# DLRM tower: low parts on VectorE alone, one product and one sum a tile, and a quarter of three tiles summed by TensorE

**Trace summary.** The page is one execution under the profiler, slowest core; times in us unless marked ns, Lnnn a source line. Parts: engine busy times, 40 slices in busy tenths (PEclk is TensorE's granted clock), DMA queues, the critical chain, the costliest instruction groups (busy, mean ns, idle before and its releaser), DMA issues.

```text
span 381.9 us, 8468 instructions
## 1 busy us (share of the span) xinstructions
PE 307.7 (81%) x3599; PEld 285.1 (75%) x3599; DVE 353.9 (93%) x233; ACT 261.1 (68%) x283; POOL 263.0 (69%) x276
## 2 busy tenths in 40 slices
PE   0664996658399959996899779994999499989786
PEld 0334996658398949895899679894989499977685
DVE  4248999999999999999999999999999999999992
ACT  2444676989678989598969986998879811212221
POOL 5777877777777777777777777777777777773000
PEclk9997898969699988999699969997899979999899
DMA  7962803101311013010311030011110100110000
GB/s 179 276 174 76 273 11 112 8 8 9 109 10 8 8 20 101 6 12 7 113 9 9 7 112 8 10 8 7 9 9 8 8 8 9 10 9 4 0 2 2
DMA packets 17519, 16.89 MB, mean 44 GB/s; under 512 B 9964, under 2 KB 15196, under 8 KB 17482
## 3 DMA queue, kind: packets, MB, share of 16 engines
q1 hardware_dynamic: 8499, 14.04, 12.0%
q0 software_dynamic: 8704, 2.25, 7.6%
q10 hardware_dynamic: 279, 0.07, 0.1%
HBM read 16.27 MB, written 0.07 MB: 43 GB/s over the span
## 4 chain that ended last, share of the span: by engine, by line
DVE 67%; issue 20%; PE 8%; ACT 2%; DMA 1%; SPq 0%; DVEq 0%
DVE z L574 33%; DVE prod L561 17%; DVE emb L536 6%; DVE picked L525 4%; DVE hot L509 2%; DVE parts L491 1%; PE mlp_ps L759 1%; DVE prod L566 1%; PE mlp_ps L660 1%; PE emb_ps L660 1%; PE emb_ps L703 1%; ACT parts L381 1%; DMA ids_all<-ids 1%; ACT parts L377 1%; DVE mlp_ps L487 1%
## 5 line engine op out<-in xcount | busy, mean ns | idle before, releaser
L291 POOL DMA_INDIRECT emb<-table,ids_all x255 | 245.4, 962 | 77.8 <-issue 77.4
L681 PE MATMUL late_ps<-parts,hot 125*128 125x160 bf16 x1920 | 141.1, 237 | 4.8 <-DVE hot L509 4.8
L681 PEld LDWEIGHTS late_ps<-parts,hot 125*128 125x128 bf16 x1920 | 138.5, 100 | 5.1 <-DVE hot L509 4.9
L574 DVE TENSOR_REDUCE z<-prod 128x256 f32<-128x4096 f32 (+3 forms) x33 | 133.5, 4087 | 0.0
L561 DVE TENSOR_TENSOR prod<-emb_ps,emb 128x4096 f32<-128x4096 f32 (+3 forms) x33 | 129.6, 3966 | 1.5
L302 ACT ACTIVATE hot<-wide,const 125x1024 bf16<-125x1024 f16 (+2 forms) x90 | 107.3, 1229 | 0.0
L311 ACT ACTIVATE hot<-hot,const 125x2048 bf16<-125x2048 bf16 (+2 forms) x57 | 99.9, 1774 | 0.1
L681 PE MATMUL rows_ps<-parts,hot 125*128 125x64 bf16 (+1 forms) x1056 | 50.4, 224 | 32.3 <-DVE picked L525 32.2
L681 PEld LDWEIGHTS rows_ps<-parts,hot 125*128 125x128 bf16 x1056 | 48.3, 116 | 35.3 <-issue 35.2
L759 PE MATMUL mlp_ps<-zT,w_sb 128*128 128x256 f32 (+1 forms) x256 | 55.2, 376 | 1.4 <-ACT zT L338 1.4
L759 PEld LDWEIGHTS mlp_ps<-zT,w_sb 128*128 128x128 f32 x256 | 47.2, 198 | 7.3 <-ACT zT L338 1.8
(11 more groups left out here) (64 smaller groups left out, 142.2 us busy)
## 6 DMA issues: line engine op xcount, KB each, us to landing
wide<-numbers_dram SPq DMA_DIRECT2D x8, 960.0 KB
emb<-table,ids_all POOLq DMA_INDIRECT x255
prod<-tables SPq DMA_DIRECT2D x4, 700.0 KB
w_sb<-w SPq DMA_DIRECT2D x1, 1024.0 KB, 5.5
w_sb<-w SPq DMA_DIRECT2D x1, 512.0 KB, 6.5
w_sb<-tables SPq DMA_DIRECT2D x1, 350.0 KB
h<-tables SPq DMA_DIRECT2D x1, 336.0 KB
prod<-tables SPq DMA_DIRECT2D x4, 81.2 KB
```

The lines of the kernel that those rows point to most:

```text
L291: nc.gpsimd.indirect_dma_start(emb[:, s, f * D:(f + 1) * D], None, gathered_tables[f - LOOKED], bass.IndirectOffsetOnAxis(ap=at, axis=0)). ...
L574: nc.vector.reduce_sum(z[:, s, first:end], prod_flat[:, first * D:end * D].rearrange("p (q d) -> p q d", d=D), AX_X).then_inc(reduced, 1)
L681: last = nc.tensor.matmul(rows_of(n, f), hot[n][0:k.rows, half % 2, a, f * HALF + i * P:f * HALF + (i + 1) * P], parts[n][0:k.rows, part, ...
```

**Starting point.**

| | us |
|---|---|
| median of 3 runs (381.89 to 384.63) | 383.03 |
| the profiled execution / its span | 383.68 / 381.9 |
| VectorE busy | 353.9 (93%) |
| TensorE matmul busy | 307.7 (81%) |
| ScalarE busy | 261.1 (68%) |
| GpSimd busy | 263.0 (69%) |
| VectorE: sums over d (L574), 33 instructions | 133.5 |
| VectorE: large products (L561), 33 instructions | 129.6 |
| GpSimd: gathers (L291, later tiles), 255 instructions; idle before them | 245.4; 77.8 |
| idle of VectorE before the third part's split (starts at 16.12), ended by ScalarE | 5.13 |
| granted clock of TensorE from 30 to 40 us / 40 to 52 / 337 to 357 / 357 to 382 | 0.70 / 0.96 / 1.00 / 0.93 |

**Task.**

```python
e = jnp.stack([tbl_f[ids[:, f]] for f in range(32)], axis=1)        # 2048 x 32 x 16, float32
z = jnp.sum(e[:, row, :] * e[:, col, :], axis=2)                    # all pairs row < col: 2048 x 496
h = jnp.concatenate([z, dense_ctx], axis=1)                         # 2048 x 512
h = jnp.maximum(h @ W_top1 + b_top1, 0.0)                           # 512
h = jnp.maximum(h @ W_top2 + b_top2, 0.0)                           # 256
y = h @ W_top3                                                      # 2048 x 1
```

**Modification.** TensorE no longer computes what is left of the first four units of the tables (`left`) and ScalarE no longer copies it (`low`): VectorE subtracts all ten low parts. The identity is loaded with the weights. ScalarE makes all ten blocks of the last kind for the second half, where VectorE made four. Each tile but the last has one large product and one sum over d instead of two of each. In tiles 0, 1 and 14 VectorE sums three quarters, and TensorE sums the first quarter in 16 accumulated matmuls that read the products with d innermost; VectorE's next product waits for that. At the end the four transposes go to one bank, and the order of ScalarE and TensorE is changed.

```diff
-PIECES = 2
+PE_TILES = (0, 1, 14)
+
 QUARTERS = 4
-
-PE_UNITS = 4
-
-EARLY_BLOCKS = 4
...
-        end_zT_ps = [emb_ps[:, 0, 0:P], mlp_ps[:, 0, 0:P], mlp_ps[:, 1, 0:P], emb_ps[:, 1, 0:P]]
+        end_zT_ps = [emb_ps[:, 0, q * P:(q + 1) * P] for q in range(QUARTERS)]
...
-            sp.dma_start(ident[:, :], identity).then_inc(ident_loaded, 16)
...
-                    pool.wait_ge(multiplied, PIECES * (tile - SLOTS + 1))
+                    pool.wait_ge(multiplied, tile - SLOTS + 1)
...
-                act.wait_ge(dist_made[n], (k.outer * (half - 1) - EARLY_BLOCKS if n == LAST else k.outer * (half - 2))
-                            + lot.stop)
+                act.wait_ge(dist_made[n], k.outer * (half - (1 if n == LAST else 2)) + lot.stop)
...
-            def low(u):
-                act.wait_ge(left_made, u + 1)
-                nc.scalar.copy(part_of(u, 2), split_ps(u)).then_inc(low_copied, 1)
-
             act.wait_ge(numbers_made, 1)
             act.dma_start(numbers_dram, numbers).then_inc(numbers_stored, 16)
             for u in range(len(units)):
-                late = u and units[u][0] != units[u - 1][0]
-                if not late:
-                    high(u)
-                if 2 <= u < PE_UNITS + 2:
-                    low(u - 2)
-                if u:
-                    middle(u - 1)
-                if late:
-
-                    high(u)
-            middle(len(units) - 1)
-
-
-            ONE = [i for i, (step, n, at) in enumerate(STEPS) if n == LAST and (
-                at if step == "distance" else at.start) >= EARLY_BLOCKS]
-            for i in ONE[0:2]:
-                hot_steps(1, i, i + 1)
+                high(u)
+                middle(u)
+
+
+            ONE = sum(n == LAST for _, n, _ in STEPS)
+            hot_steps(1, 0, 3)
             spread(0)
-            for i in ONE[2:]:
-                hot_steps(1, i, i + 1)
+            hot_steps(1, 3, 9)
             spread(1)
+            hot_steps(1, 9, ONE)
...
-                    layers_end(t // 2)
+                    copy_end_sums(0)
+                    for m in range(K3):
+                        second_relu(t // 2, m)
+                    copy_end_sums(1)
+                    copy_y(t // 2)
...
-            for q in range(QUARTERS):
+            for q in range(2, QUARTERS):
...
-                    dve.wait_ge(middle_made, u - 1)
-                    dve.wait_ge(*low_of(u - 2))
+                    dve.wait_ge(low_made, u - 1)
...
-                    if u > PE_UNITS:
+                    if u:
                         low(u - 1)
-                    if u == KINDS:
+                    if u == KINDS + 1:
                         first_one_hots(0, range(LAST))
-                    if u == KINDS + 2:
+                    if u == KINDS + 3:
...
+            def wait_for_pe(tile):
+                if tile in PE_TILES:
+
+                    dve.wait_ge(d_summed, PE_TILES.index(tile) + 1)
+
             def pairs(tile):
                 dve.wait_ge(emb_ready, 2 * (tile + 1))
                 if tile:
 
-                    dve.wait_ge(reduced, PIECES * tile)
-                for piece in range(PIECES):
-                    multiply(tile, PIECE[piece], 2 * piece)
+                    dve.wait_ge(reduced, tile)
+                wait_for_pe(tile - 1)
+                multiply(tile, sum(QUARTER, []), 0)
                 if tile < LAST_TILE:
                     select(tile + 1)
                 if tile >= SUM_SLOTS:
 
                     dve.wait_ge(transposed, tile - SUM_SLOTS + 1)
-                for piece in range(PIECES):
-                    dve.wait_ge(multiplied, PIECES * tile + piece + 1)
-                    reduce(tile, 2 * piece, 2)
+                dve.wait_ge(multiplied, tile + 1)
+                first = 1 if tile in PE_TILES else 0
+                reduce(tile, first, QUARTERS - first)
...
-            first_one_hots(1, [LAST], EARLY_BLOCKS)
...
-            def split_and_look_up():
-
-                for u in range(PE_UNITS):
-                    left(u)
-                look_up(0)
-
-            def summed(out_ps, q):
-
-                planes = prod[:, q, :].rearrange("p (d q) -> p d q", d=D)
+            def summed(out_ps, planes):
+
                 for d in range(D):
                     last = nc.tensor.matmul(out_ps, planes[:, d, :], ident[:, :], start=(d == 0), stop=(d == D - 1))
                 return last
@@ -708,26 +664,30 @@
                                         start=True, stop=True, is_transpose=True)
 
             def transpose(tile):
-                pe.wait_ge(reduced, PIECES * (tile + 1))
+                pe.wait_ge(reduced, tile + 1)
                 pe.wait_ge(dense_loaded[tile % SUM_SLOTS], 16 * (tile // SUM_SLOTS + 1))
                 pe.wait_ge(zT_copied, tile)
                 if tile % 2 == 0 and tile >= 2:
 
                     pe.wait_ge(h1_relu, K2 * (tile // 2 - 1) + 3)
-                for c in range(K1):
+                for c in range(1 if tile in PE_TILES else 0, K1):
                     last = turned(zT_ps[:, c, :], tile, c)
                 last.then_inc(transposed, 1)
 
+            def sum_first_quarter(tile):
+                pe.wait_ge(multiplied, tile + 1)
+                pe.wait_ge(zT_copied, tile)
+                summed(zT_ps[:, 0, :], prod[:, 0, :].rearrange("p (q d) -> p d q", d=D)).then_inc(d_summed, 1)
+
             def end_transpose(q):
-                before = PIECES * LAST_TILE
+                before = LAST_TILE
                 if q == 0:
 
                     pe.wait_ge(multiplied, before + 1)
-                    last = summed(end_zT_ps[q], q)
+                    last = summed(end_zT_ps[q], prod[:, q, :].rearrange("p (d q) -> p d q", d=D))
                 else:
-                    if q == 2:
-
-                        pe.wait_ge(y_copied, len(TURNS) - 1)
+
+                    pe.wait_ge(end_copied, q)
...
-            pe.wait_ge(ident_loaded, 16)
-            pe.wait_ge(minus_made, 1)
-            split_and_look_up()
+            look_up(0)
             look_up(1)
             pe.wait_ge(weights_loaded, 16 * WEIGHTS)
             for t in range(LAST_TILE + 1):
                 if t:
                     transpose(t - 1)
+                if t < 2 and t in PE_TILES:
+                    sum_first_quarter(t)
                 if t + 2 <= LAST_TILE:
                     look_up(t + 2)
                 if t >= 2 and t % 2 == 0:
@@ -820,15 +780,19 @@
                     if t == LAST_TILE - 1:
                         second_layer(t // 2 - 1, t)
                         output(t // 2 - 1)
+                        if t in PE_TILES:
+                            sum_first_quarter(t)
                 elif 3 <= t < LAST_TILE:
                     second_layer(t // 2 - 1, t)
                     output(t // 2 - 1)
             first_layer(len(TURNS) - 2)
             end_transpose(0)
             second_layer(len(TURNS) - 2, LAST_TILE)
+            end_transpose(1)
             output(len(TURNS) - 2)
             end_first_layer(0)
-            for q in range(1, QUARTERS):
+            end_first_layer(1)
+            for q in range(2, QUARTERS):
                 end_transpose(q)
                 end_first_layer(q)
             last_second_layer()
```

More of the change, by code:

```diff
@@ L52, in dlrm_tower @@
     IOTA = consts.shape[1] - max(k.inner for k in kinds)
-    WEIGHTS = 5
+    WEIGHTS = 6
     assert K1 == QUARTERS and K2 == 4 and K3 == 2 and PAIRS + ND == K1 * P and F * QUARTERS == P
@@ L61, in dlrm_tower @@
     QUARTER = [list(range(4 * q + 1, min(4 * q + 5, F // 2))) for q in range(QUARTERS)]
-    PIECE = [QUARTER[0] + QUARTER[1], QUARTER[2] + QUARTER[3]]
     STEPS = []
@@ L106, in dlrm_tower @@
         const = sb("const", [P, consts.shape[1]])
-        minus = sb("minus", [P, P], BF16)
         z_flat = z[0:HALVES * LOOKED, :, :].rearrange("p s n -> p (s n)")
@@ L158, in dlrm_tower @@
         middle_made = sem("middle_made")
-        left_made = sem("left_made")
-        low_copied = sem("low_copied")
         low_made = sem("low_made")
-        ident_loaded = sem("ident_loaded")
-        minus_made = sem("minus_made")
         blocks_found = sem("blocks_found")
@@ L181, in dlrm_tower @@
         reduced = sem("reduced")
+        d_summed = sem("d_summed")
         transposed = sem("transposed")
@@ L216, in upper @@
             return held.bitcast(BF16)[:, :, 1::2]
-        def low_of(u):
-            return (low_copied, u + 1) if u < PE_UNITS else (low_made, u + 1 - PE_UNITS)
         def part_of(u, part):
@@ L264, in _ @@
             sp.wait_ge(low_made, KINDS - 1)
-            for tensor, source in ((b1_sb[:, :], b1), (b2_sb[:, :], b2), (w3_sb[:, :], w3),
+            for tensor, source in ((ident[:, :], identity), (b1_sb[:, :], b1), (b2_sb[:, :], b2), (w3_sb[:, :], w3),
                                    (w1_sb[:, :, :], w1.rearrange("(c p) n -> p c n", p=P)),
@@ L326, in spread @@
                 if tile >= 2:
-                    act.wait_ge(multiplied, PIECES * (tile - 1))
```

(20 more changed lines are left out.)

**Predicted.** VectorE was taken to bound the kernel where the change acts, with GpSimd's gathers limiting the last tile's start. Gains of 4.6 there and 1.3 in the tail, 5.9 us off 383.0, gave 377.1 us, 8 times in 10 between 374.3 and 380.3.

**Effect.** Run time went up by 1.5%.

The changed kernel took 389.4 us (median of 4 runs, 387.5 to 390.64) against 383.22 us for the kernel before on the same chip: ratio 1.0154, 95% interval 1.0109 to 1.0198. It is slower by 1.5%, where 377.1 us had been forecast. Ratios are formed from the fast executions alone and are not the quotients of the medians; one of the four executions of the kernel without the sum of tile 14 (384.24 us) was slow and counts in its median but not in its ratio.

A forecast was written before the change was run, and what follows sets the result against it.

The forecast's parts named there:

- VectorE should save about 14 us before the last tile: Up to the last tile: VectorE, never idle from 31 us, sheds about 14 us through low parts, sums and merged instructions.
- the start-up: Before the first product: low parts should end near 38 us instead of 44.5, 6 us net.
- One product and one sum a tile: In every tile but the last: one product and one sum save about 0.1 us each, 15 times.
- ScalarE may give 3 us back: Early tiles: ScalarE, with four more blocks, may cost 3 us as a wait for the third tile's rows.
- Three quarters summed by TensorE save 3 x 2.1: Tiles 0, 1 and 14: TensorE's quarter sums save VectorE 2.1 us each, half a 4.41 us reduction.
- the strongest way to no gain: Tile 14: strided products load slowly, TensorE's sum falls behind the layers, VectorE waits about 5 us; low tail clock adds 1: 383.5.
- It cannot start before its gathers land: Last tile's product: gathers, their landing and ScalarE's two copies allow a start at 352.7 instead of 357.27, a gain of 4.6.
- The tail: After the last tile's start: VectorE keeps its 16.3 us, TensorE's last transpose follows at once instead of 1.5 late, gaining 1.3.

**Why the prediction was wrong.**

The main cause of the loss is TensorE's sum of the first quarter of tile 14. With that one sum given back to VectorE and all else kept, the kernel took 381.78 us, 0.9905 of the time before; with it the ratio is 1.0154, so it costs about 2.5%, over 9 us by the ratios (7.6 us by the medians; the last tile starts 5.9 us later in the profiled executions). It is last in TensorE's queue behind the layers of tiles 12 and 13, which end at 354.1; VectorE has finished tile 14 at 351.55 and waits 9.79 us for it before the last tile.

In the kernel before, those layers and VectorE's sums of tile 14 ended close together, at 355.73 and 357.17:

```profile
348.70 8.47 DVE L574 TENSOR_REDUCE z<-prod 128x256 f32<-128x4096 f32 x2
...
354.71 1.02 PE L804 MATMUL mlp_ps<-w_sb,h 128*128 128x1 f32 x8 [0.66 <-ACT h L358]
```

TensorE had 1.4 us to spare. From VectorE's end of tile 13 to its end of tile 14 the changed kernel takes 18.1 us instead of 20.4, since VectorE has a quarter less to sum; TensorE's layers take 20.7 us from the same point instead of 19.0, 1.7 of it in a first layer of 8.86 us at a granted clock of 0.82 (7.17 us at 1.00 before). So TensorE was 2.4 us late before its sum of 7.2 us began.

Step by step:

- **"VectorE should save about 14 us before the last tile"** added up what VectorE no longer has to do and took off a single wait. VectorE ended tile 14 5.6 us earlier (351.55 for 357.17). Its busy time did fall, by 6.2 us, and the start-up went as forecast: low parts ended at 38.05 us (38 forecast, 44.5 before), and the first product started 5.8 us earlier (6 forecast). One product and one sum a tile saved 0.06 us each and not 0.1 (20.26 us a tile for 20.38). Three waits in tiles 1 and 2, 5.63, 1.94 and 0.90 us, took 8.5 us back where 3 had been allowed for.
- **"ScalarE may give 3 us back"** named the right mechanism with too small a size. The wait for the looked-up rows of tile 2 was 5.63 us: TensorE's matmuls waited 3.98 us for ScalarE's blocks and then took 11.23 us at a granted clock of 0.74, where the kernel before took 8.81 us at 0.96. With four blocks given back to VectorE, and the sums left on TensorE, that wait vanished and tile 2 started 7.9 us earlier.
- **"Three quarters summed by TensorE save 3 x 2.1"** failed in all three tiles. For tiles 0 and 1 the 2.1 us each were taken off in front of a wait: with all three sums given back to VectorE the ratio was 0.9905, as with tile 14 alone. For tile 14 the term is not a gain of 2.1 but the loss above.
- **The step that failed** is the one that was not laid on the rows: that TensorE would be ready for tile 14. The sum that gave 377.1 us has the last tile start at 352.7 and has no term for a wait there; it started at 361.34, after a wait of 9.79 us. The case was named as the strongest way to no gain, with a wait of about 5 us, half of what came, and 1 us of low clock in the tail. Its total was put at 383.5 (377.1, 5 and 1 make 383.1), which is no loss; slower by over 1% had a chance of 0.03. The rows of before held it: 1.4 us of slack on TensorE leave no room for any sum, and VectorE was to finish earlier still. The strided sum of 7.2 us had a near row as well, the last tile's own sum with d outermost, 3.74 us. With the quarter of tile 14 written with d outermost the sum took 3.82 us and the kernel 385.42 us, ratio 1.0072: of the 2.5% between 1.0154 and 0.9905 the stride makes about 0.8%, and the sum at its place in the queue about 1.7% (each ratio is known to 0.2 to 0.5%).
- **"It cannot start before its gathers land"**, 352.7, was 2.2 us too late and not what held the tile. GpSimd's issues did not fall behind: the last started at 347.16 (347.29 before, 1.5 us later forecast). From the end of a tile's last gather to ScalarE's copy it took 1.4 us, not 2, where four one-hot blocks had been given back to VectorE (328.02 to 329.43). That puts the limit near 350.5, and with those blocks and all three sums given back the last tile did start at 351.65. What stood above it in the changed kernel, behind the sum, was ScalarE's order: its copy for the last tile comes behind the copy of y from the layers of tiles 12 and 13, 354.17 in the changed kernel, so without the sum of tile 14 the last tile started at 355.46.
- **The tail.** VectorE's stretch kept its length (361.34 to 377.69, 16.35 for 16.3), and the last transpose followed 0.2 us behind it instead of 1.5. But from there to the end took 7.85 us where it had taken 6.86, at a granted clock of 0.80 from 377 us on against 1.00 before; of the forecast 1.3 us about 0.3 came.

Back to the stride. The whole strided sum took 7.2 us against 3.8 with contiguous columns, and its weight loads had a median of 312 ns against 192, both at a granted clock of 1.00. The Trainium skill, page "Advanced Engine Details and Errata", section "SBUF Cachelines", says that SBUF has lines of 16 bytes, that at least two hits on a line are needed to hide the access latency, and that accesses each on a new line pay. The trace agrees with that rule: with d innermost the columns of a weight load lie 16 float32 numbers apart, each on a line of its own. That the lines are the reason is not shown, as no run here tried another distance.

What stays open: the medians of the changed kernel and of the one without the sum of tile 14 lie 7.6 us apart, their profiled executions 4.1 us (387.5 and 383.41). Of the start of the last tile, 5.9 us earlier, 1.8 are lost again at the end of the second one: its store of the output, issued at 377.92, is 3.7 us from the end of the span, where the changed kernel's, issued at 383.82, is 1.9. Why is not known. The low granted clock in TensorE's last chain is not the work of the sum of tile 14: without it the first layer of tiles 12 and 13 still took 8.86 us, at 0.81. It took 8.68 to 8.86 us in the four kernels with sums in tiles 0 and 1 and 7.17 us at 1.00 in the three without, one profiled execution each; whether the early sums bring the low clock is not shown.

**What to carry to other kernels.**

Before work is moved from the bounding engine to another, lay the receiving engine's queue beside the point where the result is needed: here TensorE's matmuls were busy 81% of the span before the change, and it had 1.4 us of slack in the one stretch that counted. Time saved in front of a wait was worth nothing here, so the moved piece must be judged in its own tile; in tile 14, just ahead of the last one, no later tile could hide the late result. When the layout of a product is left as it is for the sake of the engine that writes it, price the read with its stride.

**What the runs showed of the hardware that was not expected.**

- Weight loads of 128 columns of float32 that lie 64 bytes apart took 312 ns (median) and a sum of 16 float32 matmuls with them 7.2 us, at a granted clock of 1.00 and at 0.76 (in part 0.50) alike; with contiguous columns 192 ns and 3.8 us at 1.00.
- GpSimd issued its 272 gathers almost on the same schedule in all seven kernels: the last started between 347.2 and 348.5 us, though VectorE's work beside it was changed much. At 21.25 us for a tile's 17 gathers against VectorE's 20.26 us a tile, a lead of VectorE is taken back at about 1 us a tile once it meets them.
